# A graph network on one core: twelve row buffers instead of eight in the last layer, and an earlier reload of x

### What does this kernel compute?

```python
h = relu(layernorm(x)); h = (h @ W_lin) @ W_gcn
x = x + relu(layernorm(segment_sum(h[src] * norm, dst)) * gamma + beta)   # layer 0
h = relu(layernorm(x)); q = h @ Wq + bq; k = ea @ Wk + bk; v = ea2 @ Wv + bv
score = (q[src] * k).sum(head) * scale       # layer 1: its segments are the src nodes
attn  = segment_softmax(score, src)
x     = x + segment_sum(v * attn, src) @ Wo + bo
```

### What does the change do?

`SLOTS` becomes 12, so that a load of the first pass waits for unit n - 6. To make room in the on-chip memory, the masks (`others`) lie in the room of `place` (the places of the first steps, whose rows have been sent by then), and the output stage's buffers `y` and `aT` in that of `kv_rows`. `POOL_STEPS[0]` becomes 110: SP loads the rows of steps 0 to 112 in `scatter_stage`, then waits for layer 0's sums and reloads x, then loads the rows of steps 113 to 138. POOL's scatter of steps 110 to 135 now stands in the node stage's part of its program, without another instruction between. The gathers of keys, which POOL issues among its steps, have to lie before step 110; an assertion says so, and their places are the same. Three semaphores of the path for unsorted edges, which these inputs do not take, are merged into one.

```diff
-SLOTS = 8
+SLOTS = 12
-POOL_STEPS = (124, 136)
+POOL_STEPS = (110, 136)
...
+    assert max(gathers) < POOL_STEPS[0]
...
-            sp.wait_ge(m["dst_padded"], 1)
+            sp.wait_ge(m["padded_d"], 1)
...
-                    ("others", [P, OTHERS, 2 * SGC, P], BF16), ("kT", [P, 2, SGE], F32), ("ex", [P, 2, SGE], F32), ("exT", [P, 2, SGE], F32),
-                    ("aT", [P, 2, HEADS, P], F32), ("has", [P, TILES], F32), ("y", [P, 2, PARTS, D], F32), ("rl", [P, STILES], F32), ("mx", [P, 2, STILES], F32), ("floor", [P, 1], F32),
+                    ("kT", [P, 2, SGE], F32), ("ex", [P, 2, SGE], F32), ("exT", [P, 2, SGE], F32),
+                    ("has", [P, TILES], F32), ("rl", [P, STILES], F32), ("mx", [P, 2, STILES], F32), ("floor", [P, 1], F32),
...
+            words = OTHERS * 2 * SGC * P // 2
+            sent = m["place"][:, :, :].rearrange("p i s -> p (i s)")[:, 0:words]
+            m["others"] = sent.bitcast(BF16).rearrange("p (u c n) -> p u c n", u=OTHERS, c=2 * SGC)
+            read = m["kv_rows"][:, :, :, :].rearrange("p u c w -> p (u c w)")
+            m["y"] = read[:, 0:2 * PARTS * D].rearrange("p (u q d) -> p u q d", u=2, q=PARTS)
+            m["aT"] = read[:, 2 * PARTS * D:2 * PARTS * D + 2 * HEADS * P].rearrange("p (u h n) -> p u h n", u=2, h=HEADS)
```

More of the change, by code:

```diff
@@ L132 @@
 SHIFT_STEPS = -(-(NT * PARTS + 4 * HEADS) // STREAMS)
-assert BATCH_T < X_OVERWRITTEN <= N // P and HC * (P + GW) <= X_OVERWRITTEN * D and SENT_BY[-1][1] <= POOL_STEPS[0] and SHIFT_STEPS <= POOL_STEPS[0]
+assert BATCH_T < X_OVERWRITTEN <= N // P and HC * (P + GW) <= X_OVERWRITTEN * D and SHIFT_STEPS <= POOL_STEPS[0]
 assert NT % BATCH_T == 0 and BATCH_T >= 8 and NT - BATCH_T <= N // P < NT
@@ L1077, in sync @@
         with sp.If(out_of_order(m, sp) > 0):
-            sp.wait_ge(m["dst_padded"], 1)
+            sp.wait_ge(m["padded_d"], 1)
             load_key(m, sp, "dst", m["raw"]["dst"], "keys_loaded")
-            sp.wait_ge(m["src_padded"], 1)
+            sp.wait_ge(m["padded_d"], 3)
             load_key(m, sp, "src", m["mask"].bitcast(I32), "src_loaded")
             sp.dma_start(node_tiles(m["g_dram"]), m["acc"][:, :, :]).then_inc(m["g_stored"], 16)
-            sp.wait_ge(m["empty_ready"], 1)
+            sp.wait_ge(m["padded_d"], 2)
             t3 = in_partitions(m["table_d"][0:NGD * GE, :])
@@ L1103, in gpsimd @@
             pool.wait_ge(m["tile_added"], TILES)
-            pool.memset(m["raw"]["dst"][:, :], PAD_KEY).then_inc(m["dst_padded"], 1)
+            pool.memset(m["raw"]["dst"][:, :], PAD_KEY).then_inc(m["padded_d"], 1)
             pool.memset(m["empty"][:, :, 0:1], 0)
-            pool.memset(m["empty"][:, :, 1:2], PAD_KEY).then_inc(m["empty_ready"], 1)
+            pool.memset(m["empty"][:, :, 1:2], PAD_KEY).then_inc(m["padded_d"], 1)
             pool.wait_ge(m["g_ready"], 1)
-            pool.memset(m["mask"][:, :].bitcast(I32), PAD_KEY).then_inc(m["src_padded"], 1)
+            pool.memset(m["mask"][:, :].bitcast(I32), PAD_KEY).then_inc(m["padded_d"], 1)
             pool.iota(m["tile_numbers"][:, :], [[1, NT]], base=0, channel_multiplier=0, allow_small_or_imprecise_dtypes=True)
@@ L1111, in gpsimd @@
             pool.iota(m["row"][:, :].bitcast(F32), [[P, COLS]], base=NGD * GE + 1 - W * P, channel_multiplier=1,
-                      allow_small_or_imprecise_dtypes=True).then_inc(m["junk_d"], 1)
+                      allow_small_or_imprecise_dtypes=True).then_inc(m["padded_d"], 1)
             scatter(nc, m, pool, m["table_d"], m["staged_d"], m["scattered_d"])
@@ L1128, in vector @@
             dve.wait_ge(m["g_ready"], 1)
-            dve.wait_ge(m["junk_d"], 1)
+            dve.wait_ge(m["padded_d"], 4)
             one = "p (j a) -> p j a"
@@ L2018 @@
     src_hot src_hot_read spread_ready src_counted row_base_ready
-    hot_ready ranked selected counted places_ready keys_ready ones_ready rulers_ready dst_padded src_padded half_summed scaled_q
+    hot_ready ranked selected counted places_ready keys_ready ones_ready rulers_ready padded_d half_summed scaled_q
     planes_ready planes_stored w_transposed wT_ready w12_summed w12_ready wvo_summed wvo_ready
@@ L2024 @@
     hots_ready group_summed group_read tile_summed tile_added
-    g_ready g_stored empty_ready emptied_d junk_d placed_d rows_d sorted_d part_counted part_summed past_ready past_summed
+    g_ready g_stored emptied_d placed_d rows_d sorted_d part_counted part_summed past_ready past_summed
     l0_hot l0_summed l0_added x_ready x_stored x_reloaded
@@ L2181, in gnn_kernel @@
                     ("agg", [P, STILES, VW], F32), ("kv_rows", [P, SLOTS, SGC, ROW], F32), ("G", [P, GSLOTS, P], F32),
-                    ("others", [P, OTHERS, 2 * SGC, P], BF16), ("kT", [P, 2, SGE], F32), ("ex", [P, 2, SGE], F32), ("exT", [P, 2, SGE], F32),
-                    ("aT", [P, 2, HEADS, P], F32), ("has", [P, TILES], F32), ("y", [P, 2, PARTS, D], F32), ("rl", [P, STILES], F32), ("mx", [P, 2, STILES], F32), ("floor", [P, 1], F32),
+                    ("kT", [P, 2, SGE], F32), ("ex", [P, 2, SGE], F32), ("exT", [P, 2, SGE], F32),
+                    ("has", [P, TILES], F32), ("rl", [P, STILES], F32), ("mx", [P, 2, STILES], F32), ("floor", [P, 1], F32),
                     *((n, [P, COLUMNS], F32) for n in ("gmax", "mnew", "drop", "shift", "decay"))):
                 m[name] = place(back, name, shape, dt)
+            words = OTHERS * 2 * SGC * P // 2
[4 more added lines that the diff above has]
+            m["aT"] = read[:, 2 * PARTS * D:2 * PARTS * D + 2 * HEADS * P].rearrange("p (u h n) -> p u h n", u=2, h=HEADS)
+            assert words <= FIRST_STEPS * STREAMS
             layer1, output = layer1_stage(nc, m), output_stage(nc, m)
```

### What did one profiled run look like?

One profiled execution on the slowest core, in us unless ns is written; L12 is line 12 of the kernel. 1 busy time (PEld: TensorE's weight loads), 2 busy tenths in 40 slices (PEclk: granted clock), 3 DMA queues, 4 the chain that ended last, 5 costly groups with the idle time before them and its releaser, 6 DMA issues.

```text
span 3433.1 us, 63589 instructions
## 1 busy us (share of the span) xinstructions
PE 2681.0 (78%) x20446; PEld 1948.8 (57%) x20446; DVE 2393.8 (70%) x4642; ACT 1883.2 (55%) x6125; POOL 2054.3 (60%) x2014
## 2 busy tenths in 40 slices
PE   3446666888888778770067988988998999999998
PEld 2124443555555445440034777777777777888887
DVE  7799989999989789770196444444444445888876
ACT  0234447888878778750055544444544555666663
POOL 2488868888888888887785666666766660000000
PEclk7556667999999999995578999999999999999999
DMA  3255543555554555556688989889988997777761
GB/s 89 100 185 179 176 166 113 174 167 174 175 177 163 178 178 175 179 178 207 232 271 259 322 313 325 309 313 316 324 317 316 329 321 228 221 222 222 222 188 38
DMA packets 407230, 750.43 MB, mean 219 GB/s; under 512 B 47610, under 2 KB 283214, under 8 KB 406906
## 3 DMA queue, kind: packets, MB, share of 16 engines
q1 hardware_dynamic: 277866, 438.42, 41.0%
q0 software_dynamic: 96160, 291.60, 23.1%
q10 hardware_dynamic: 32880, 16.39, 1.6%
HBM read 500.16 MB, written 246.06 MB: 217 GB/s over the span
## 4 chain that ended last, share of the span: by engine, by line
PE 40%; DMA 16%; POOL 15%; DVE 13%; issue 7%; ACT 4%; DVEq 0%; SPq 0%; POOLq 0%; ACTq 0%
DMA kv_rows<-table_s 15%; POOL table_s L575 14%; PE bank L1605 10%; PE bank L1578 7%; PE bank L1004 5%; PE bank L1587 4%; PE bank L1596 3%; PE bank L899 3%; DVE parts L808 2%; PE bank L985 2%; DVE others L1061 2%; PE bank L1572 2%; ACT work L689 2%; PE bank L946 1%; POOL ring L563 1%
## 5 line engine op out<-in xcount | busy, mean ns | idle before, releaser
L575 POOL DMA_INDIRECT table_s<-ring,place x1612 | 1812.8, 1125 | 666.7 <-issue 430.0
L1061 DVE SCALAR_TENSOR_TENSOR others<-kv_rows,iota_h 128x768 bf16<-128x768 f32 (+1 forms) x392 | 296.4, 756 | 487.0 <-DMA kv_rows<-table_s 484.9
L650 ACT ACTIVATE row_base<-row_base 128x196 f32<-128x196 f32 x1414 | 495.9, 355 | 214.6 <-DVE row_base L744 214.6
L1605 PE MATMUL bank<-kv_rows,exT 128*128 128x129 f32 x3576 | 482.0, 281 | 23.8 <-DVE agg L1711 23.5
L1578 PE MATMUL bank<-kT,G 128*128 128x512 f32 (+2 forms) x1192 | 474.3, 507 | 0.3 <-ACT kT L1633 0.3
L1605 PEld LDWEIGHTS bank<-kv_rows,exT 128*128 128x128 f32 x3576 | 438.4, 195 | 42.6 <-DVE agg L1711 41.7
L1640 ACT COPY exT<-bank 128x384 f32<-128x384 f32 x596 | 267.9, 483 | 353.4 <-PE bank L1596 351.6
L1004 PE MATMUL bank<-parts,work 128*128 128x384 bf16 x2401 | 428.0, 329 | 0.0
L689 ACT CAST work<-bank 128x392 bf16<-128x392 f32 x784 | 353.6, 501 | 135.0 <-PE bank L985 122.4
L1633 ACT COPY kT<-bank 128x384 f32<-128x384 f32 x596 | 271.8, 483 | 236.4 <-PE bank L1587 234.7
L1587 PE MATMUL bank<-ident,kv_rows 128*128 128x128 f32 x1788 | 289.1, 280 | 83.4 <-DMA kv_rows<-table_s 82.7
(11 more groups left out here) (301 smaller groups left out, 3898.6 us busy)
## 6 DMA issues: line engine op xcount, KB each, us to landing
kv_rows<-table_s SPq DMA_DIRECT2D x196, 816.0 KB
ring<-in_kv SPq DMA_DIRECT2D x278, 512.0 KB
kv_rows<-table_s SPq DMA_DIRECT2D x204, 408.0 KB, 4.1
ring<-in_kv POOLq DMA_DIRECT2D x124, 512.0 KB, 6.3
table_s<-ring,place POOLq DMA_INDIRECT x1612
G<-G_dram SPq DMA_DIRECT2D x400, 64.0 KB
G_dram<-gst ACTq DMA_DIRECT2D x50, 256.0 KB, 4.1
x_dram<-xres ACTq DMA_DIRECT2D x5, 640.0 KB, 5.2
```

Source lines behind the costliest of these rows:

```text
L575: pool.indirect_dma_start(out=m["table_s"], out_offset=bass.IndirectOffsetOnAxis(ap=m["place"][0:n, i, k:k + 1], axis=0), in_=m["ring"][0: ...
L650: last = nc.scalar.activation(at, at, ACT.Identity, accum_out=m["place_f"][:, i % 2, h * STREAMS // 2 + k:h * STREAMS // 2 + k + 1])
L1061: return dve.scalar_tensor_tensor(out=out, in0=keys.to_broadcast(shape), scalar=first_node, in1=iota.to_broadcast(shape), op0=ALU.subtract ...
L1605: last = pe.matmul(out, m["exT"][:, of, j * P:(j + 1) * P], m["kv_rows"][:, slot(n) + h, j, D:D + VW], start=(h == 0 and j == 0), stop=(h ...
```

### How long did it take before?

| | us |
|---|---|
| median of 3 runs (lowest, highest) | 3441.53 (3437.43, 3453.37) |
| the profiled execution's own time | 3435.14 |
| its span, first to last instruction | 3433.1 |
| PE busy in the span | 2681.0 |
| DVE busy | 2393.8 |
| POOL busy | 2054.3 |
| ACT busy | 1883.2 |

### Faster or slower?

Run time went down by 4.4%.

The changed kernel takes 3288.78 us (median of 4 runs, 3284.15 to 3294.0) against 3441.06 us (median of 4, 3437.43 to 3453.37) beside it: ratio **0.9564, 95% interval 0.9538 to 0.959**. Forecast were 3311 us and 3283 to 3367. Its profiled execution took 3284.15 us with a span of 3282.4, 150.7 us less than the span of before.

The account below looks back on a forecast made before the run. No engine bounds the whole span; time lies in stages with different limits, two open to this change. Gains of 17 + 100 + 7 = 124 us from 3435.1 give 3311 us, range 3283 to 3367.

Parts of the forecast that it names:

- two stretches: 1550 to 1700 us, where only POOL works, and the first pass beside the scatter, 1883 to 2837 us.
- the signs named: Profile after: reload near 1552 us, DVE's wait some 17, first last-layer load about 1849, POOL's waits for sums some 100.
- Part 1, the earlier reload: Start of the last layer: x reloaded 14 POOL steps earlier removes SP's wait for stores of G; gain 17 us.
- The first unit's load: Start of the first pass: not delayed by two more loads behind it on the same queue, since issue follows use.
- Part 2, the lead: First pass: twelve slots let loads go out two units earlier; a unit falls from 5.20 to 4.65 us, gain 100 us.
- POOL's capacity: First pass: POOL can do a step in 11.5 us and a unit in 4.0, so it stays ahead.
- signs that I had given for being wrong: First load after 1860 us, unit above 4.85 us, or SP waiting for sent rows ahead of the second pass.
- Part 3, the gap: Second pass: PE's 6.97 us wait behind the reload of x into `ring` goes, SP being further ahead; gain 7 us.
- The DMA-bound case: First pass: full DMA engines at a lower rate hold a unit at about 4.95 us; 3367 us, 23% chance.
- the slower case: First pass: outstanding rows starve POOL, whose steps exceed 15.8 us; at 17 us a step about 3515 us, 4% chance.

Follow-up runs that it names:

- The run with 3 steps: Changed kernel with x reloaded 3 steps of SP's row loads earlier than in the kernel before, not 14: 3291.8 us, ratio 0.9565.
- without masks: Changed kernel with PE leaving out the mask products of every unit in both passes of the last layer: 4.13 us a unit, 394 GB/s.
- the light PE: Changed kernel with PE leaving out the mask products and two of three products of each group's sums: 3.98 us a unit, 403 GB/s.
- free scatter: Changed kernel with POOL's allowed lead over the summed units raised from 2 units to 24: 3288.88 us, ratio 0.9557.

### Why was the prediction right, and where its sizes were off?

- **The whole.** The time lies near the fast end of the range. The sum forecast was 124 us and 150.7 came, which is what the upper bounds of the three parts add up to (17 + 124 + 9 = 150). That is partly chance: the first part went beyond its bound, the second reached it, and the third came out at its lower end.
- **The views** pointed to the right places: two stretches, and the rest moved by some 3 us. Of the signs named, the reload's issue (1548.6 us, 1552 forecast) and DVE's wait for x (16.6, 17 forecast) came as said; the first load of the last layer (1839.8, 1849 forecast) and POOL's waits for sums (13.6, 100 forecast) did not.
- **Part 1, the earlier reload.** The mechanism was right: the node stage ends near 1720 us (1721 forecast), SP's wait for the stores of G goes, and the pass begins when step 135 is sent. The run with 3 steps shows that it is this and not the length of the move. The size was 17 forecast, with 17 as the upper bound; 23.5 were measured in the pair of profiles. They are made of three terms. From SP's last loads into `ring` to its first load of the last layer it took 19.0 us before and 1.8 after: 17.2 us, as forecast. Those last loads went out at 1846.94 before and at 1837.98 after, 9.0 us earlier; I had put this at nothing. And the first unit's load took 7.13 us from issue to landing instead of 4.39, which took 2.7 us back. How much of the 9.0 us is the change stays open. They went out at 1846.9 and 1843.2 us in the two traces with the late reload, and at 1836.4 to 1843.3 in the eleven with the early one; and 3.3 of the 9.0 us are there already when POOL begins step 110 (1548.3 and 1545.0 us).
- **The first unit's load** I had called undelayed by the loads behind it. That holds: with the reload alone, 8 row buffers, PE starts 7.2 us after the issue as with 12, and with 12 and a late reload 4.4. What I had missed is what lies ahead of it. With an early reload the load goes out 1.8 to 2.2 us behind SP's last 1 MB into `ring`, and POOL is still scattering; with the late one SP's last loads lie 19 to 20 us back and POOL has stood still for over 10 us (from 1854 us on in the kernel before, for 27.6 us in all). The DMA share is 0.98 from 1840 to 1842 us in the changed kernel, and was 0.42 from 1866 to 1868 before. Whether SP's 1 MB or POOL's writes make the load late no run tells apart.
- **Part 2, the lead.** The lateness of 1 to 3 us and the lead of a whole unit were right (ten slots do as well as twelve). The term that was mis-sized is the DMA engines' work in a unit. I took a share of 1.0 at 362 to 377 GB/s for their limit and put the unit at 4.65 us. The changed kernel runs at 1.00 and 361 GB/s with PE full, and the runs without masks and with the light PE reach 394 and 403 GB/s at shares of 1.02 and 1.03. Worked out from these shares, the engines' time for one unit's transfers, an estimate, is no constant: 0.91 x 5.18 = 4.71 us before, 4.52 in the changed kernel, 1.02 x 4.13 = 4.21 without masks, 1.03 x 3.98 = 4.10 with the light PE. A price from the first of them, which I took as the far end, is too high. Part of the fall is that POOL lags behind its pace, so a unit has less scatter beside it: a step goes over 3.1 units with the light PE (12.37 us at 3.98) instead of 2.875. By the share of the scatter alone (0.64 of a step of 10.26 us) I estimate this at 0.2 of the 0.6 us. Why the rest of the packets' time falls when the engines are fuller was not tried. PE's 4.52 us was the bound, and the gain was the upper end that I had given, 124 us.
- **POOL's capacity** was over-estimated for the changed kernel. I took its idle time off the step and got 11.5 us. The step is 13.47 us in the changed kernel (51 intervals in 687.2 us), where the pace asks for 2.875 x 4.52 = 13.0; so POOL fell behind and SP waited 9.9 us for it. (That POOL stood still for 9.5 us at the start of the pass is part of this: without that halt, in the run with a free scatter, SP waited 0.3 us at the same 13.5 us a step.) With ten slots the step is 13.0 us, paced, with 69 us of waits for PE, so it could go in about 12. In the steps of the changed kernel the copy of line 563 takes 0.88 us (the median) instead of some 0.22 before and with ten slots, and about one indirect DMA in eight takes over 1.5 us (54 of 416 from 1900 to 2600 us), against 17 of 373 before. Why was not tried and stays open. SP's wait for sent rows was also one of the signs that I had given for being wrong. It came, without the loss that was to go with it, so it was a bad sign to name.
- **Part 3, the gap** was wrong in its cause: more row buffers do not let SP go ahead, since the 4 buffers of G hold it. The gap did not go. It is 4.71 us in the changed kernel and 4.8 in its second trace, 5.4 with the slots alone, 5.9 with ten and 6.7 with the free scatter, against 6.97 before and 6.5 with the reload alone. So at most some 2 us of it are the slots' doing. Eight buffers of G, which take it out, show that the lead was what was missing. The prediction's three more units were also a wrong count: 12 groups against 8 are four units of the second pass, had nothing else held SP.
- **The rule of the Trainium skill** that HBM binds at about 358 GB/s a core (DMA: Bandwidth & Descriptors, section Where 436 GB/s comes from) gave an estimate of 4.62 us for the unit; 4.52 were measured. The 403 GB/s over 700 us contradict it as a limit for one core working alone. The Trainium skill says elsewhere (HBM Reference, section Specifications (TRN2)) that a core streaming alone measures about 425 GB/s; the run with the light PE agrees with that better, at 403.
- **The rivals.** The DMA-bound case is out for 12 slots as for 10, since PE is full in both. POOL did not starve, but at 13.47 us a step it was nearer to the 15.8 of the slower case than my 11.5 made it look.

### What carries over to other kernels?

When a load is late by a little and each time, room for one more unit can be worth the whole of the loss, as it was here: compare the time from issue to use with the time that the buffers give, and count in units of the loop. Before adding more, list every ring that the issuing engine waits on in turn, because the shortest sets the lead (here G's, in the second pass). A stage that is moved forward gains only up to the next thing that its successor waits for, so look for that wait in the list before moving it further: 3 steps did what 14 did.

### What did the hardware show that I had not expected?

- A DMA share of 1.00 is not full: 361 and 367 GB/s at 1.00, 394 at 1.02, 403 at 1.03 with the same kinds of transfers. With 12 slots DVE waited for rows again only at 403 (188.7 us from 1900 to 2600 us, none at 394).
- The same first load of the last layer came 4.4 and 4.5 us before PE's first product when SP's last loads lay 19 to 20 us back and POOL stood still (2 traces), and 6.9 to 7.7 us before it when it went out 1.8 to 2.2 us behind 1 MB of other loads with the scatter at work (11 traces).
- The same scatter step of POOL took 10.26 us with DVE idle, 12.39 in the pass without masks and 13.47 in the pass with 12 slots, with no wait for PE to speak of in either.
